# A slot's value tiles issued between its tile of scores and its tile of maxima, in a causal attention block on one core

### What is the reference?

```python
Q = (x @ Wq.T).reshape(b, t, 16, 8)
latent_k, latent_v = x @ Wk_down.T, x @ Wv_down.T          # t = 2048, latent 64
logits = einsum(einsum(Q, q_to_latent), latent_k) / 8
attn = softmax(where(causal, logits, -1e30))
heads = einsum(einsum(attn, latent_v), v_up)
x = layernorm(x + heads.reshape(b, t, 128) @ Wout.T)
x = layernorm(x + fp8(x) @ fp8(weight).T + bias)
```

### What was edited?

The loop over the tiles of maxima of a slot moves from ahead of the value tiles and the diagonal value pieces to behind them. `value_diagonal` also turns the maxima of a later unit at its last step, so this turn moves ahead of the tiles of maxima too. Slots below zero, which have no values, keep their order.

```diff
@@ -984,15 +984,15 @@
                     turn_y(TURN_Y_AT[g])
                 if g in LINEAR_AT:
                     linear(LINEAR_AT[g])
-                if g >= 0:
-                    for i in range(S_UP_TO[g - 1], S_UP_TO[g]):
-                        max_tile(i)
                 for i in range(max(g - LAG - BC, 0), min(g + 1, NT)):
                     u = UNIT_OF[i]
                     if VALUE_SLOT[i] == g and i - F[u] < BC * UNITS[u][0]:
                         value_tile(i)
                 if g in DIAGONAL_AT:
                     value_diagonal(*DIAGONAL_AT[g])
+                if g >= 0:
+                    for i in range(S_UP_TO[g - 1], S_UP_TO[g]):
+                        max_tile(i)
             pe.wait_ge(heads_scaled, len(TRIPLETS))
             pe.wait_ge(s_reduced, REDUCED[NT - 1])
             turn_heads_half(0)
```

### Where does the old version spend its time?

One profiled execution on the slowest core, in us unless ns is written; L12 is line 12 of the kernel. 1 busy time (PEld: TensorE's weight loads), 2 busy tenths in 40 slices (PEclk: granted clock), 3 DMA queues, 4 the chain that ended last, 5 costly groups with the idle time before them and its releaser, 6 DMA issues.

```text
span 477.7 us, 25586 instructions
## 1 busy us (share of the span) xinstructions
PE 436.7 (91%) x10948; PEld 291.6 (61%) x10948; DVE 380.3 (80%) x836; ACT 385.1 (81%) x818; POOL 185.6 (39%) x517
## 2 busy tenths in 40 slices
PE   5499988999999989999999999999999999999971
PEld 1366755766676657566666665666666766767460
DVE  4466897789898898888989898889798998988007
ACT  3178877888988869898888887789898898989952
POOL 6247873666866222363522121124325211112101
PEclk9799999999999999999999999999999999999986
DMA  4482212130312200110100101000100000000000
GB/s 142 132 218 56 54 52 63 28 84 5 75 47 76 53 3 3 25 32 3 55 25 6 51 3 52 5 3 3 52 5 3 26 3 3 4 4 3 3 3 22
DMA packets 10576, 17.75 MB, mean 37 GB/s; under 512 B 1488, under 2 KB 7008, under 8 KB 10464
## 3 DMA queue, kind: packets, MB, share of 16 engines
q1 hardware_dynamic: 9776, 15.10, 11.7%
q0 software_dynamic: 192, 0.52, 0.4%
q10 hardware_dynamic: 496, 0.51, 0.4%
HBM read 11.78 MB, written 4.19 MB: 33 GB/s over the span
## 4 chain that ended last, share of the span: by engine, by line
PE 69%; ACT 12%; DVE 8%; issue 5%; POOL 2%; DMA 2%; SPq 1%; ACTq 1%; DVEq 0%; POOLq 0%
PE t_bank L811 21%; PE o_bank L818 20%; PE s_all L794 20%; ACT probs L655 8%; DVE tile_max L1059 4%; ACT q_aug L672 2%; PE t_bank L765 2%; PE t_bank L872 1%; PE t_bank L874 1%; PE t_bank L864 1%; PE t_bank L894 1%; POOL y L542 1%; DMA q2l_sb<-in_q2lT 1%; PE t_bank L883 1%; PE t_bank L774 1%
## 5 line engine op out<-in xcount | busy, mean ns | idle before, releaser
L655 ACT ACTIVATE probs<-t_bank 128x512 f32<-128x512 f32 (+3 forms) x640 | 317.2, 534 | 54.0 <-PE t_bank L811 38.5
L794 PE MATMUL s_all<-k_aug,q_aug 72*32 72x512 bf16 (+3 forms) x2560 | 239.3, 351 | 12.4 <-DMA k_aug<-k_parts 4.6
L811 PE MATMUL t_bank<-q_aug,k_aug 99*32 99x512 bf16 (+3 forms) x2560 | 245.0, 349 | 4.7 <-ACT q_aug L672 4.2
L1059 DVE TENSOR_REDUCE tile_max<-s_all 128x2 f32<-128x1024 f32 x192 | 228.4, 1218 | 25.5 <-PE s_all L794 23.1
L818 PE MATMUL o_bank<-probs,v_head 128*32 128x128 f32 x4352 | 228.0, 272 | 6.0 <-issue 5.0
L818 PEld LDWEIGHTS o_bank<-probs,v_head 128*32 128x32 f32 x4352 | 142.1, 110 | 60.5 <-issue 8.4
L794 PEld LDWEIGHTS s_all<-k_aug,q_aug 72*32 72x32 bf16 x2560 | 75.8, 96 | 48.4 <-DVE tile_max L1059 26.3
L1072 DVE CUSTOM_DVE_ANT_0 masked_scores<-s_all,mask 128x128 bf16<-128x128 f32 x192 | 86.0, 487 | 18.5 <-PE s_all L794 11.9
L811 PEld LDWEIGHTS t_bank<-q_aug,k_aug 99*32 99x32 bf16 x2560 | 76.8, 94 | 31.5 <-ACT q_aug L672 13.8
L479 POOL CAST max_parts<-neg_max 128x4 bf16<-128x4 f32 x64 | 12.4, 194 | 125.3 <-DVE neg_max L1078 125.2
L491 POOL TENSOR_SCALAR_AFFINE_SELECT probs<-probs 128x512 f32<-128x512 f32 x64 | 40.8, 638 | 45.3 <-ACT probs L655 28.3
(11 more groups left out here) (116 smaller groups left out, 263.5 us busy)
## 6 DMA issues: line engine op xcount, KB each, us to landing
q_aug<-q_parts_dram SPq DMA_DIRECT2D x15, 288.0 KB
k_aug<-k_parts_dram SPq DMA_DIRECT2D x45, 96.0 KB
q_parts_dram<-q_parts SPq DMA_DIRECT2D x10, 128.0 KB, 2.6
k_parts_dram<-k_parts SPq DMA_DIRECT2D x9, 128.0 KB, 3.3
xT_sb<-in_xT SPq DMA_DIRECT2D x3, 256.0 KB, 3.5
out<-z SPq DMA_DIRECT2D x3, 256.0 KB, 4.0
xT_sb<-in_xT ACTq DMA_DIRECT2D x1, 256.0 KB, 3.2
q_parts_dram<-q_parts POOLq DMA_DIRECT2D x2, 128.0 KB, 2.5
```

Source lines behind the costliest of these rows:

```text
L655: act.activation(probs[:, p + o:p + CW], t_bank[BANK_T[g] % T_RING][:, o:CW], ACT.Exp).then_inc(t_exped, 1)
L794: mm = pe.matmul(s_bank[i % S_RING][m:m + COL, 0:w], q_aug[0:ROWS, u % Q_RING, r * BT + m:r * BT + m + COL], keys, start=True, stop=c > 0)
L811: mm = pe.matmul(bank[m:m + COL, o:CW], k_aug[0:MAXED, j // BC, h, j % BC * BT + m:j % BC * BT + m + COL], q_aug[0:MAXED, u % Q_RING, o:CW ...
L1059: dve.tensor_reduce(tile_max[:, u % M_RING, r:r + 2, cc], scores, AX.X, ALU.max).then_inc(s_reduced, 1)
```

### How fast was the old version?

| | before |
|---|---|
| device time, median of 3 | 480.7 us (480.43 to 480.8) |
| the profiled execution, its time and its span | 479.41 us, 477.7 us |
| TensorE busy, matmuls and weight loads | 436.7 us and 291.6 us |
| ScalarE busy | 385.1 us |
| VectorE busy | 380.3 us |
| GpSimd busy | 185.6 us |
| mean granted TensorE clock | 0.981 |

### What happened to the run time?

Slower: a run takes 0.69% more time than it did.

| | before | after |
|---|---|---|
| device time, median of 11 runs each | 480.53 us | 483.74 us (481.83 to 484.67) |
| ratio after to before, 95% interval | | 1.0069 (1.005 to 1.0088) |
| the profiled execution, its time and its span | 479.41 us, 477.7 us | 483.74 us, 482.0 us |
| TensorE busy, matmuls and weight loads | 436.7 us, 291.6 us | 439.4 us, 292.7 us |
| ScalarE, VectorE, GpSimd busy | 385.1, 380.3, 185.6 us | 386.2, 380.9, 185.6 us |

The kernel became 0.7% slower. The last line of the table is worked out from the start times in the two traces. It leaves out the start and the tail, and its 385.08 - 381.41 = 3.67 us is the loss to explain: the two medians lie 3.21 us apart. In the two profiled executions, which lie 4.3 us apart, the stretch ahead of it took 1.64 us more and the tail 0.99 us less.

A forecast was written before the change was run, and what follows sets the result against it. The prediction took TensorE, issuing in order, to bound the stretch that changes. A gain of 3.9 us at triplet beginnings less 2.2 us of longer waits gave -1.7 us, so 479.0 us, range 475.0 to 483.0.

The forecast's parts named there:

- only turns its cycle of scores, maxima and values around: In even slots with one tile of each kind, the work between tiles is unchanged; most of the 26.3 us wait stays.
- the order matters where the number of value tiles varies: At a triplet's start, two value tiles, 0.43 us, run inside a maxima wait; a single one, about 0.21 us, leaves it.
- net about 0.21 us for each of the 18 triplets: At triplets behind the first column, value tiles moved into the wait of a tile of maxima save 3.9 us in all.
- counter-term: Values waiting for the sums to be copied now also hold a tile of maxima: 15 waits at some 0.15 us, 2.2 us back.
- strongest way to slower: At nearly every triplet earlier values wait longer, VectorE starves; 24 at 0.21 us, about 485.7 us at worst; slower 0.26.
- the 483 us given for it in part: Some 483 us, if the longer waits of values and VectorE's starving at the triplets come true only in part.

### Why the kernel became slower, and where the prediction went wrong

The main cause: in one slot of each unit, five ahead of the unit's slot without values, VectorE has no pair to reduce and waits for just the tile of maxima that TensorE issues there. The change puts that slot's value tile, 0.22 us, in front of it (in the second column, other value pieces). VectorE's next two pair reductions, 1.23 and 1.20 us, run end to end from that tile, and the tile of maxima in the slot without values needs the second of them. In the unit that was followed, one of the third column, VectorE frees its banks 2.9 us behind the late tile; TensorE's own way there was 3.05 us before the change and is 2.83 us after it, so the tile now waits. No value tile is left in that slot to give the time back. In the second to fourth columns these slots without values take 3.26 us more, of 3.67 us lost there. Putting only the one slot five ahead back to the old order (64 of 640 slots) brought the kernel to 480.24 us, 1.0006 times the time before (0.9989 to 1.0024); changing only that slot in the old kernel cost 7.6 us. There most of the loss lies two slots ahead of the slot without values, so this run shows that the slot's order is costly, and not by which wait the full change is slow.

- The prediction said that TensorE, issuing in order, bounds the stretch, and that the change only turns its cycle of scores, maxima and values around where each slot has one of each. That held in sum: slots that are neither without values nor at a triplet's beginning changed by 0.16 us together over three columns, single ones by up to 0.23 us either way.
- It said that the order matters where the number of value tiles varies. That was right too, but it looked at one such place only, the beginning of a triplet. It put nothing down for the slot without values ahead of every unit's diagonal, and that is where 3.26 us went.
- The step that failed: "net about 0.21 us for each of the 18 triplets", 3.9 us gained. It took the values at a triplet's beginning to be ready and held only by a tile of maxima that waits. That was read from one place, the start of the fourth column, and multiplied by 18. In 15 of the 18 triplets the values were not ready before the change either: their first weight load started 0.06 or 0.07 us after ScalarE had copied the sums away. The mechanism, value tiles that run inside the wait of a tile of maxima, worked in two triplets. There the slot fell from 1.47 to 0.92 us (start of the fourth column) and from 1.36 to 0.76 us (start of the third), 1.15 us together. In four other triplets this slot grew from 1.41 to 1.63 us, in nine by 0.06 us. Gain and counter-term together were forecast as -1.7 us; the four slots at the triplets' beginnings came to +0.24 us.
- Its strongest way to slower was that values reached earlier wait longer for the copied sums, and VectorE starves behind them. These waits did grow, from 8.4 to 10.7 us. But with the maxima put first again in just the slots where a triplet's values begin, the kernel took 484.27 us, and the slots at the triplets' beginnings had lost only 0.24 us, so that was not the main cause. That the 483 us given for it in part lies near the measured time is luck. VectorE did wait 4.2 us longer for its tiles, 2.1 us of that at the triplets' beginnings.
- The range, 475 to 483 us, ended 0.74 us below the measured 483.74 us.

Two handovers set the scale. A reduction that ended at 235.17 + 1.20 = 236.37 us let the next weight load start at 236.41 us. The Trainium skill, page Perfetto Trace Analysis, section DVE / Act Engine Instruction, says that an instruction's end is reported when it pushes its semaphore update, which other engines see only once it has propagated; the 0.04 us here agree. In the other direction a reduction started 0.44 us after the start of its last tile's first matmul, 233.94 against 233.50 us. The same page, section Tensor Engine Instruction, says that a matmul's end in the profile is estimated, which is why starts are compared here.

What stays open: 0.64 us of the 3.67 us didn't come back with that one slot. The second column's slots without values still took 0.70 us more than before the change; there the slot five ahead holds the last diagonal pieces of the unit before, and their chain was not followed. When the maxima run one slot less ahead (15, 19, 27 and 35 slots), the new order is also slower than the old, 483.37 against 477.68 us, while the slots without values take hardly longer. There 3.11 us of the 5.65 us lost from the second column on lie in the four slots at the triplets' beginnings; which wait makes that difference was not isolated.

### What carries over to other kernels?

Before two kinds of work are swapped on an in-order engine, look for the moments at which another engine has nothing else to do and waits for one of them, and try that piece first there. In this kernel the price didn't show at the swap, but where the other engine's chain came back, in a slot that held none of the work that was moved. Before a gain that was seen at one place is multiplied, look at the other places for what the moved work waits for: here it waited for something else in 15 of 18.

### What did the runs show that was not expected?

- With leads of 15, 19, 27 and 35 instead of 16, 20, 28 and 36 the old order took 477.68 us, 0.9952 times the time before (0.9932 to 0.9972).
- One value tile put ahead of a tile of maxima in 64 of 640 slots cost 7.6 us, more than doing the same in all slots, 3.2 us: with the new order in the neighbouring slots too, a value tile stands again between that tile and the one that waits for VectorE.
- The sum of a weight load's waits can fall (26.3 to 24.5 us for VectorE's pairs) while the kernel becomes slower.
